# Reordering ScalarE's and VectorE's work at the entry of the first attention

### What does this kernel compute?

```python
x = x + 0.5 * ffn(layernorm(x), ...)      # FFN0: the change is in here
x = x + retention(layernorm(x), ...)
x = x + 0.5 * ffn(layernorm(x), ...)      # FFN1

def ffn(x):                               # b=2 per core, s=256, d=128, 16 heads of 64
    xn = rmsnorm(x, gamma1)
    q = rope(heads(xn @ q_w + q_b), theta)  # pairs (even, odd) turned by cos/sin of pos * theta
    k = rope(heads(xn @ k_w + k_b), theta)
    v = heads(xn @ v_w + v_b)
    attn = softmax(causal(q @ k.T / 8))
    attn_out = (attn @ v) @ o_w + o_b + xn
    an = rmsnorm(attn_out, gamma2)
    return shared_expert(an) + top3_of_31_experts(an) + an + attn_out
```

### Which lines change?

On ScalarE the exponential's table is fetched right behind the sine of the angles, ahead of the copy of the cosine and sine tables into CS. The biases of unit 0 stand ahead of the roundings of both value pieces, which then alternate with the biases of units 1 and 2; the last roundings of q and k come behind them. On VectorE the cosine product of unit 0 comes ahead of the low part of the first value piece, the sine product behind it, and the low part of the second value piece moves behind the rotation of unit 1. `rotate_straight` and `rotate_exchanged` are the two halves of what `rotate` did. No instruction is added or removed.

```diff
--- before.py
+++ after.py
@@ -1131,18 +1131,18 @@
             high_part(FFN0, 0, 0, col("g1"))
             act.wait_ge(s_angle, N_ANGLES)
             act.activation(waves, reduced, ACT.Sin).then_inc(s_sin, 1)
+            fetch_exp()
             act.wait_ge(s_turned, 1)
             act.activation(CS[:, :].rearrange("p (k b i) -> p b k i", k=2, b=4),
                            SP2[:, :, 0:2 * QUARTER].rearrange("p b (k i) -> p b k i", k=2), ACT.Copy).then_inc(s_sin, 1)
-            high_weights(FIRST_WEIGHTS[2])
-            high_weights(FIRST_WEIGHTS[3])
             act.wait_ge(s_prep, N_PREPARED)
             biased(FFN0, 0)
+            high_weights(FIRST_WEIGHTS[2])
+            biased(FFN0, 1)
+            high_weights(FIRST_WEIGHTS[3])
+            biased(FFN0, 2)
             high_weights(FIRST_WEIGHTS[4])
-            biased(FFN0, 1)
             high_weights(FIRST_WEIGHTS[5])
-            biased(FFN0, 2)
-            fetch_exp()
             high_part(FFN0, 0, 1, col("g1"))
             for j in range(2):
                 values(FFN0, j)
@@ -1768,6 +1768,16 @@
                 tile = qk_tile[u % QKS]
                 dve.tensor_tensor(two(tile), two(tile), table(cosT), ALU.mult).then_inc(qk_cos.sem, 1)
 
+            def rotate_straight(layer, u):
+
+                dve.wait_ge(*qk_read(layer, u))
+                dve.tensor_tensor(two(swap_tile[u % 2]), two(qk_tile[u % QKS]), table(cosT), ALU.mult).then_inc(qk_cos.sem, 1)
+
+            def rotate_exchanged(layer, u):
+
+                dve.wait_ge(qk_turned.sem, qk_turned.at(layer, u + 1))
+                dve.tensor_tensor(two(turn_tile[u % 2]), two(turned_ps[u]), table(sinT), ALU.mult).then_inc(qk_mul.sem, 1)
+
             def rotate(layer, u):
 
                 tile, swapped = qk_tile[u % QKS], swap_tile[u % 2]
@@ -1788,10 +1798,8 @@
                     return
                 turn = turn_tile[u % 2]
                 if by_pe(layer, u):
-                    dve.wait_ge(*qk_read(layer, u))
-                    dve.tensor_tensor(two(swapped), two(tile), table(cosT), ALU.mult).then_inc(qk_cos.sem, 1)
-                    dve.wait_ge(qk_turned.sem, qk_turned.at(layer, u + 1))
-                    dve.tensor_tensor(two(turn), two(turned_ps[u]), table(sinT), ALU.mult).then_inc(qk_mul.sem, 1)
+                    rotate_straight(layer, u)
+                    rotate_exchanged(layer, u)
                     return
                 if by_dma(layer, u) and by_pe(layer, u - 2):
                     dve.wait_ge(qk_rot.sem, qk_rot.at(layer, u - 1))
@@ -2065,13 +2073,14 @@
             low_part(FFN0, 0, 0, col("g1"))
             dve.wait_ge(s_xin[1], 16)
             variance(FFN0, xin, 1)
+            dve.wait_ge(s_sin, 3)
+            rotate_straight(FFN0, 0)
             low_weights(FIRST_WEIGHTS[2])
-            low_weights(FIRST_WEIGHTS[3])
-            dve.wait_ge(s_sin, 3)
-            rotate(FFN0, 0)
+            rotate_exchanged(FFN0, 0)
             rotate_sum(FFN0, 0)
             normalised(FFN0, xin, 1)
             rotate(FFN0, 1)
+            low_weights(FIRST_WEIGHTS[3])
             low_weights(FIRST_WEIGHTS[4])
             attention(FFN0)
             routing(FFN0)
```

### Where does the old version spend its time?

The page is one execution under the profiler, slowest core; times in us unless marked ns, Lnnn a source line. Parts: engine busy times, 40 slices in busy tenths (PEclk is TensorE's granted clock), DMA queues, the critical chain, the costliest instruction groups (busy, mean ns, idle before and its releaser), DMA issues.

```text
span 317.2 us, 6984 instructions; the slowest of 8 cores (315.3 to 317.2 us)
## 1 busy us (share of the span) xinstructions
PE 305.1 (96%) x2300; PEld 259.4 (82%) x2300; DVE 235.1 (74%) x751; ACT 227.4 (72%) x635; POOL 160.2 (51%) x255
## 2 busy tenths in 40 slices
PE   8699999999999999999999979999999999999996
PEld 7557777787799999997889867777778679999995
DVE  3798788865469848869599599978994735794773
ACT  3688778959896767536467846678885897586782
POOL 3156988976334544524158354687898633140000
PEclk9999999999999999999999999999999999999999
DMA  6892554242568099200011001111210003708900
GB/s 131 222 275 67 180 156 153 100 167 78 125 110 259 6 190 299 79 0 0 2 66 69 2 0 67 63 73 66 101 70 33 2 2 99 265 11 179 312 25 17
DMA packets 20226, 32.68 MB, mean 103 GB/s; under 512 B 3296, under 2 KB 6368, under 8 KB 20064
## 3 DMA queue, kind: packets, MB, share of 16 engines
q1 hardware_dynamic: 20192, 32.26, 35.5%
HBM read 24.25 MB, written 0.39 MB: 78 GB/s over the span
## 4 chain that ended last, share of the span: by engine, by line
PE 80%; DVE 6%; ACT 5%; DMA 4%; POOL 2%; issue 2%; SPq 2%; DVEq 0%; ACTq 0%; POOLq 0%
PE bank L1162 10%; PE scores L1162 10%; PE transposes L1446 8%; PE scores L1227 8%; PE transposes L1162 7%; PE bank L1446 7%; PE transposes L1245 6%; PE bank L1195 5%; PE bank L1258 5%; DMA G<-in_wv 2%; PE bank L1259 2%; PE scores L1231 2%; ACT G L919 2%; PE scores L1578 1%; PE bank L1442 1%
## 5 line engine op out<-in xcount | busy, mean ns | idle before, releaser
L919 ACT ACTIVATE G<-scores,negm 128x128 f32<-128x128 f32 (+1 forms) x128 | 52.2, 422 | 16.4 <-DVE negm L1841 8.7
L787 POOL TENSOR_SCALAR G<-G,rinv 128x128 f32<-128x128 f32 (+1 forms) x128 | 52.8, 431 | 13.1 <-DVE rinv L1849 13.1
L1000 ACT ACTIVATE V<-scores,c_cols 128x256 f32<-128x256 f32 x86 | 40.0, 475 | 15.1 <-PE scores L1162 15.0
L1162 PE MATMUL scores<-actH,hi_rew 128*128 128x256 f32 x84 | 35.7, 425 | 0.0
L1930 DVE TENSOR_TENSOR V<-V,C 128x256 f32<-128x256 f32 x68 | 32.7, 509 | 3.4 <-ACT V L1000 3.2
L742 POOL TENSOR_TENSOR E<-E 128x512 f32<-128x512 f32 x25 | 31.9, 1274 | 6.2 <-DMA E<-E 4.4
L1446 PE MATMUL transposes<-V,c_rew 128*128 128x256 f32 x114 | 34.1, 380 | 0.0
L1227 PE MATMUL scores<-E 64*128 64x128 f32 (+1 forms) x256 | 29.6, 350 | 0.3 <-DVE E L1759 0.3
L906 ACT ACTIVATE PT<-transposes 128x768 f32<-128x768 f32 x32 | 26.2, 819 | 3.9 <-PE transposes L1245 3.9
L1000 ACT ACTIVATE V<-transposes,c_cols 128x256 f32<-128x256 f32 x42 | 20.0, 476 | 10.4 <-PE transposes L1162 10.2
L1245 PE MATMUL transposes<-c_identf,G 128*128 128x128 f32 x192 | 26.5, 274 | 0.7 <-ACT PT L906 0.4
(11 more groups left out here) (339 smaller groups left out, 888.9 us busy)
## 6 DMA issues: line engine op xcount, KB each, us to landing
C<-gates SPq DMA_DIRECT2D x34, 256.0 KB, 8.3
E<-E SPq DMA_DIRECT2D x50, 128.0 KB, 2.1
PT<-gates SPq DMA_DIRECT2D x18, 256.0 KB, 6.6
staged<-in_rew SPq DMA_DIRECT2D x7, 256.0 KB, 7.1
c_rew<-in_rew SPq DMA_DIRECT2D x7, 256.0 KB, 3.0
c_decay<-in_decay SPq DMA_DIRECT2D x1, 1024.0 KB, 6.8
G<-G SPq DMA_DIRECT2D x8, 128.0 KB, 2.1
G<-in_wv SPq DMA_DIRECT2D x2, 256.0 KB, 7.5
```

Source lines behind the costliest of these rows:

```text
L787: last = pool.tensor_scalar(w, w, rinv[:, n % NPB, q, h:h + 1], 1.0, ALU.mult, ALU.mult)
L919: last = act.activation(prob[:, u % NPB, h, a:b], S[u % 2][:, h, a:b], ACT.Exp, bias=negm[:, u % 2, q, h:h + 1], scale=-1.0 if layer == FF ...
L1000: act.activation(hsb[e % NH], h_ps(e), ACT.Gelu, bias=col("shb1") if k == 0 else col("reb1", k - 1)).then_inc(h_out.sem, 1)
L1162: last = pe.matmul(dst, w if tok is None else y, y if tok is None else w, start=k == 0, stop=k == 2)
```

### How long did it take before?

| | us |
|---|---|
| median of 3 runs | 318.49 (318.34 to 318.5) |
| the profiled execution's own time | 318.96 |
| span of the slowest core in that profile | 317.2 (cores: 315.3 to 317.2) |
| PE busy | 305.1 (96%) |
| DVE busy | 235.1 (74%) |
| ACT busy | 227.4 (72%) |
| POOL busy | 160.2 (51%) |

### Faster or slower?

New time over old: 1.0033, so close to no change.

The changed kernel took 319.75 us, median of 6 runs (319.73 to 320.28). The kernel before took 318.5 us in the same comparison (318.34 to 318.84). Some executions fall in a slower state of the chip (here one of the kernel before, at 362.04 us); medians and ratios are of the others. The ratio is 1.0033, with a 95% interval of 1.002 to 1.0047: the change made the kernel slower, by 1.05 us by the ratio and 1.25 by the medians, where 0.85 us faster was forecast.

The account below looks back on a forecast made before the run. The prediction took TensorE's entry wait, ahead of its gapless run from about 24 us, as the bound: 1.5 us gained less 0.65 on VectorE gives 0.85, so 318.49 - 0.85 = 317.65 us, range 317.1 to 318.35.

Parts of the forecast that it names:

- TensorE waits at the entry for unit 0's biases, and the entry sets the end: TensorE stands still until unit 0's biases end at 14.35 us; gapless from about 24 us, so entry gains should reach the end.
- The table load fits into the gap behind the sine at 1.28 us: On ScalarE, the load moves from 17.19 us to behind the sine at 9.69; the CS copy ends at about 11.8, not 11.21.
- strongest danger: On ScalarE, the table load, moved among the weight transfers, takes some 3 us instead of 1.28.
- The biases and the sum of unit 0 come 1.65 and 1.5 us earlier: Unit 0's biases on ScalarE end near 12.7 us, 1.65 earlier; its sum starts near 14.85 instead of 16.36, 1.5 earlier.
- the three terms named: Behind unit 0's biases: rounding of the first value piece about 0.6 us, its low part 0.69, sine product about 0.7.
- The moved low part costs 0.65 us of VectorE's list: The second value piece's low part takes 0.65 us of VectorE's full list; k's last low part starts only 0.85 us earlier.
- The way to the other side: Slower table load, or later CS copy and biases, plus 0.65 us on VectorE delay unit 3's pair: 319.2 us, chance 0.06.

### Why was the prediction wrong, point by point?

**The main cause.** The changed kernel is slower because two VectorE instructions now stand back to back where GpSimd's sum comes up, and the second has to wait for GpSimd. The change puts the low part of the second value piece directly ahead of the low part of q's last columns on VectorE. GpSimd's sum for unit 1 comes up while the first of the two runs, gets in between them, and the second waits until GpSimd is done. That low part takes 1.90 us instead of 0.81 on seven of the eight cores. VectorE's list is full from there to the low part of k's last columns, for which TensorE waits ahead of unit 3's pair (the first products that need the last columns of q and k), so the 1.09 us reach that pair undiminished. With the value piece's low part put ahead of the rotation of unit 1, q's low part took 0.81 us again on seven cores (0.87 on one) and the kernel 318.37 us, 0.33 us above the kernel before and a ratio of 1.0001 (0.9977 to 1.0025), where the change stands at 1.25 us and 1.0033 and, repeated, at 1.0031. With only GpSimd's start put behind q's low part, this took 0.81 us on all cores and the kernel 318.54 us, a ratio of 1.0017. The converse was run too: the kernel before, with nothing but that one low part moved behind the rotation of unit 1, took 319.98 us against 318.04.

**TensorE waits at the entry for unit 0's biases, and the entry sets the end: right.** From unit 3's pair to the end every core needs 293.6 to 294.4 us in either kernel.

**The second cause.** Unit 0's biases gained less than VectorE's list lost by the moved low part. Measured from ScalarE's first rounding of the activations to unit 3's pair, a core of the kernel before with its value pieces in time took 13.35 us (mean of five). Both kernels that had the change without the wait took 13.8 us: 0.22 us less up to the biases' end, 0.60 to 0.64 us more of VectorE's list. With the wait of 1.09 us it was 14.83 us (mean of seven cores). So on such a core the change cost 1.5 us; the time of the slowest core rose by less, since in the profiled execution of the kernel before that was core 2, with late value pieces and at 14.59 us.

**The table load fits into the gap behind the sine at 1.28 us: right.** It took 1.28 us at its new place as at the old one; no run shows the 3 us that the forecast named as its strongest danger. The copy into CS then ended at 12.23 us on the slowest core, and the biases waited not for it but for TensorE's pair. With the load put back to its old place the changed kernel took 319.97 us, beside 319.94 with it behind the sine.

**The biases and the sum of unit 0 come 1.65 and 1.5 us earlier: right for one core, wrong for the kernel.** Counted from ScalarE's first rounding of the activations, the sum of core 2 started 7.93 us later before and 6.40 after, 1.53 us less. But core 2 was the core whose value pieces landed latest in that execution. On cores 4 and 6 they were late by less, and the biases gained 0.80 us. On core 1 they were there in time, as on four others, and the biases ended 4.55 us after the same rounding before and 4.37 after: a gain of 0.18 us. The forecast took its gain from the slowest core of one profile as if it were the kernel's. The sum behind it is also loose by a little: biases at 12.7 us with the three terms named (0.6, 0.69 and 0.7 us) give 14.69 us for the sum of unit 0, where 14.85 was written; measured from the biases' end it was 2.03 us on most cores, 14.73 by that count. And 318.49 - 0.85 is 317.64, not 317.65. Neither matters to the outcome.

**The moved low part costs 0.65 us of VectorE's list: right for the instruction, and this is the step where the forecast failed.** From the start of unit 0's sum to that of q's low part VectorE took 2.63 us before (mean of eight cores), and 3.27 us with the low part in between and no wait, 0.64 us more. But the forecast then carried q's low part along at its old 0.81 us. A cost of meeting GpSimd was put at nothing, without a reason: each duration was taken from its old place, where no GpSimd instruction was waiting between two such instructions. In the new place it came to 1.09 us. On a core with its value pieces in time the sum is then not 1.5 us gained less 0.65, but 0.2 gained less 0.65 less 1.09: 1.5 us lost.

**The way to the other side.** The forecast named a slower time of 319.2 us, by a slower table load or later biases, with a chance of 0.06. Neither happened. What did happen was visible in the kernel before: GpSimd's sum comes up 0.22 us after VectorE has begun its next instruction behind the rotation and ends only 1.14 us after that instruction's end, taking 1.73 us there and 1.80 at the next unit, while the same sum of two 128x512 tiles, made 25 times later in that kernel, took 1.27 us:

```profile
L742 POOL TENSOR_TENSOR E<-E 128x512 f32<-128x512 f32 x25 | 31.9, 1274 | 6.2 <-DMA E<-E 4.4
```

A sum that takes longer than usual and ends at a fixed distance from VectorE's instruction (1.12 to 1.15 us on the eight cores) was the sign that the two exclude each other.

**Why the two engines wait for each other.** The Trainium skill's page "SBUF — State Buffer", section "Who interferes with whom", has the rule: a VectorE instruction with two inputs in SBUF contends with a GpSimd instruction that reads SBUF, and the pair of ports that they share is an exclusive lock. The traces agree: the same pair of instructions cost VectorE 1.09 us on core 0 and GpSimd some 0.7 us on core 6 (2.32 against 1.60), and the reductions that followed, which read PSUM, took 0.41 and 0.67 to 0.68 us beside GpSimd's sum as well as without it. The same section of the Trainium skill says: "Issue order, not op shape, decides who blocks." That the shape does not decide, the traces bear out: with the two low parts exchanged it was the value piece's that waited, at 1.75 us for 0.68. That the order of issue does, they do not show: on core 0 and on core 6 GpSimd's sum came up 0.22 and 0.23 us after VectorE had begun the first low part, and it went ahead of the second on the one and behind it on the other.

**Left open.** Why GpSimd got in between on seven cores of the changed kernel (six when it was repeated, all eight with the table load put back) and on five of the kernel before with the one move, and VectorE on the rest, is not settled; GpSimd's sum came up 0.22 or 0.23 us after the first low part on nearly all cores of either outcome. The two kernels without the wait took the same time to unit 3's pair, but their medians are 0.17 us apart (318.37 and 318.54), and that was not explained. Why the first rounding came 0.40 us later in the profiled execution of the changed kernel is open too. Nor was the order of the biases and roundings on ScalarE tried alone.

### What carries over to other kernels?

Before moving a VectorE instruction with two SBUF inputs, look up in the timeline what GpSimd does at its new place. Two such instructions back to back, with a GpSimd instruction coming up during the first, can cost the second nearly the whole length of GpSimd's (here 1.09 us, where the sum alone takes 1.27). A reduction from PSUM in second place lost nothing (0.41 us beside GpSimd's sum and without it). And read a gain on several cores before counting on it: a wait for a DMA on the slowest core of one profile may be that core's alone.

### What did the runs show of the hardware?

- GpSimd's sum of two 128x512 fp32 tiles took 1.27 us undisturbed. When it came up during a VectorE instruction with two SBUF inputs, it ended 1.11 to 1.16 us after the end of the one it waited for: 1.60 to 1.73 us in all, and 2.32 us where VectorE's next instruction went first.
- The blocked engine shows no idle time in the profile. The wait lies inside the instruction's duration (1.90 for 0.81 us, 1.75 for 0.68), so a longer mean of one form is the thing to look for.
- With the two low parts exchanged, TensorE stood idle for 2.26 us in the midst of work. On core 2 its granted clock was then 0.50, the lower level of 1.2 GHz, in the stretches from 22 to 25 us, and the core's span was 319.9 us; cores 3 and 4 kept 1.00 after the same idle time and spanned 317.6 us. So the idle time alone did not decide it.
